# A vision tower on one core: the first block of x loaded alone, weight norms summed by one product, other feature buffers in the first steps, and attention's head in a new order

**Trace summary.** How to read it: one execution, slowest core, us unless ns; L and a number is a source line. 1 busy time by engine, 2 the same in 40 slices (tenths; PEclk the granted TensorE clock), 3 DMA queues, 4 the chain that set the end, 5 groups by cost and what they waited for, 6 DMA issues and landing times.

```text
span 830.6 us, 14451 instructions
## 1 busy us (share of the span) xinstructions
PE 776.8 (94%) x5356; PEld 609.4 (73%) x5357; DVE 528.0 (64%) x976; ACT 413.1 (50%) x554; POOL 117.0 (14%) x140
## 2 busy tenths in 40 slices
PE   2999999999999779989999999999999999997998
PEld 2998999999999436768665667767667667765666
DVE  5689999999998689887288459533333333313333
ACT  3888888897887645533433437322222222221111
POOL 0000000000000001133301111155111111027500
PEclk9999999999999899999999999999999999999999
DMA  9481111112010300502991001151111111113200
GB/s 363 119 246 49 45 50 38 59 33 65 32 63 32 106 1 1 224 30 101 282 273 35 13 24 34 41 142 33 40 37 33 39 38 33 27 36 93 77 19 20
DMA packets 25751, 62.85 MB, mean 76 GB/s; under 512 B 4556, under 2 KB 13024, under 8 KB 25584
## 3 DMA queue, kind: packets, MB, share of 16 engines
q1 hardware_dynamic: 21056, 46.43, 18.5%
q0 software_dynamic: 4224, 10.58, 4.5%
q10 hardware_dynamic: 432, 5.31, 1.6%
HBM read 54.69 MB, written 7.61 MB: 75 GB/s over the span
## 4 chain that ended last, share of the span: by engine, by line
PE 56%; DVE 23%; ACT 12%; issue 6%; DMA 2%; POOL 1%; SPq 0%; DVEq 0%; ACTq 0%; POOLq 0%
PE ps L1767 16%; PE ps L1625 10%; PE ps L1780 9%; PE ps L1646 6%; DVE split L943 5%; ACT split L669 5%; PE ps L1463 4%; ACT feat L660 4%; PE ps L1774 3%; DVE feat L936 3%; PE ps L1583 3%; ACT feat L659 2%; DVE feat L939 2%; DVE turns L935 2%; DVE scratch L1129 1%
## 5 line engine op out<-in xcount | busy, mean ns | idle before, releaser
L1767 PE MATMUL ps<-ex,sx_t 128*128 x600 | 142.5, 379 | 3.7 <-issue 2.5
L1480 PE MATMUL ps<-w,split 128*128 (+1 forms) x1536 | 132.0, 248 | 8.2 <-DVE split L943 8.2
L1480 PEld LDWEIGHTS ps<-w,split 128*128 128x128 f16 x1536 | 127.7, 99 | 12.8 <-issue 9.1
L1463 PE MATMUL ps<-w_tok_sb,feat 128*128 (+1 forms) x704 | 120.3, 332 | 15.4 <-ACT feat L660 15.1
L1463 PEld LDWEIGHTS ps<-w_tok_sb,feat 128*128 128x128 f32 x704 | 116.7, 194 | 15.2 <-issue 15.2
L1625 PE MATMUL ps<-x,sh 128*128 128x512 f16 (+2 forms) x600 | 118.9, 343 | 0.7 <-POOL x L584 0.7
L1767 PEld LDWEIGHTS ps<-ex,sx_t 128*128 128x128 f16 x600 | 58.6, 98 | 61.4 <-issue 8.6
L1377 DVE TENSOR_SCALAR sx_t<-ps 128x256 f16<-128x256 f32 x40 | 17.0, 425 | 133.2 <-PE ps L1760 132.8
L832 ACT ACTIVATE sh_h<-ps,gu_down 128x512 f32<-128x512 f32 x48 | 33.0, 688 | 127.0 <-PE ps L1625 127.0
L1625 PEld LDWEIGHTS ps<-x,sh 128*128 128x128 f16 x600 | 50.6, 99 | 50.6 <-issue 4.6
L879 ACT COPY hid_t<-ps 128x768 f32<-128x768 f32 x40 | 32.0, 799 | 110.8 <-PE ps L1774 110.4
(11 more groups left out here) (217 smaller groups left out, 947.1 us busy)
## 6 DMA issues: line engine op xcount, KB each, us to landing
stage<-gu SPq DMA_DIRECT2D x36, 320.0 KB, 3.0
ex_raw<-gu SPq DMA_DIRECT2D x8, 768.0 KB, 20.5
ex_raw<-gu SPq DMA_DIRECT2D x16, 384.0 KB, 22.7
ex_dn_sb<-ex_dn SPq DMA_DIRECT2D x8, 576.0 KB, 7.6
x_sb<-x_t SPq DMA_DIRECT2D x8, 512.0 KB, 9.8
w_tok_sb<-w_tok ACTq DMA_DIRECT2D x1, 4032.0 KB, 17.5
slots_y<-sy SPq DMA_DIRECT2D x40, 96.0 KB, 1.6
rows_x<-xn POOLq DMA_DIRECT2D x4, 512.0 KB, 3.4
```

Source lines behind the costliest of these rows:

```text
L1463: ins = mm(ps[:, j, 0:D], feat[slot_][:, which, j * P:(j + 1) * P], flat[:, bass.ds((3 * t + i) * 2 * D + which * D, D)], start=first and ...
L1480: ins = mm(ps[:, j, D:2 * D], split[i - 1][:, low, which, j * P:(j + 1) * P], weights(w_low, which), start=False, stop=last and which == 1 ...
L1767: ins = mm(ps[:, 3 * n + q, :], sx_t[n][:, x, k], ex16[:, bass.ds(e * SPLIT + at_, PIECE)], start=m == 0, stop=m == 4)
```

**Timings so far.**

| what | value |
| --- | --- |
| median of 3 runs | 830.71 us (829.38 to 831.42) |
| the profiled execution | 832.49 us, span 830.6 us |
| TensorE matmul busy | 776.8 us (94%) |
| VectorE busy | 528.0 us (64%) |
| ScalarE busy | 413.1 us (50%) |
| mean granted TensorE clock | 0.984 of full speed |

**Reference program.**

```python
def reference(x, cls_tok, freq, W, w_qkv, temp, w_out, b_out, gate_w, shared_*, routed_*):
    # tokens: 6 frequency bands, sine and cosine of every value, one product
    xb = 2.0 * jnp.pi * x[..., None] * freq                       # (4, 3, 512, 192, 6)
    feat = jnp.concatenate([jnp.sin(xb), jnp.cos(xb)], axis=-1)
    h = jnp.einsum('bnf,of->bno', feat.reshape(4, 512, -1), W)    # W is (192, 6912)
    h = concatenate([cls_tok, h], axis=1)
    # attention on the normalised rows
    n = layernorm(h)
    w = (n @ w_qkv).reshape(b, n, 12, 64).transpose(0, 2, 1, 3)
    w_normed = w / max(sqrt(sum(w * w over tokens)), 1e-12)
    Pi = softmax(sum(w_normed ** 2, axis=-1) * temp)              # over the tokens
    dots = einsum('bhn,bhnd->bhd', Pi / (sum(Pi) + 1e-8), w * w)
    h = h + (-(w * Pi) / (1 + dots)) @ w_out + b_out
    # mixture of experts on the normalised rows: SwiGLU experts, router softmax, top 2
    return h + shared_experts(layernorm(h)) / 2 + routed_experts(layernorm(h))
```

**Change tried.** It has four parts, and they meet on the three engines' programs.

1. Loads. The first block of x (with the first step's weights and the frequencies) is loaded alone. ScalarE issues the other token weights only when it has landed; SyncE waits for all of these, then loads the second block of x under a semaphore of its own, then the rest of this half.
2. Token weight norms. The maximum over the partitions, found with a transpose and a trip through DRAM, is replaced by a sum over the partitions: one product of a matrix of ones with the four norms, into free columns of a PSUM bank, after step (1, 0); VectorE copies it.
3. Other feature buffers in trips 0 and 1; in trip 2 the steps are made in the order 2, 1, 0, so that TensorE's first step of trip 2 is the last one made. ScalarE's expert norm pieces 0 and 1 stand behind the sines of (2, 2), pieces 2 and 3 behind those of (2, 1). What SyncE loads behind them is unchanged: reloads of the two staging buffers (each waiting for its norm piece), the second half of x, the constants, then piece 4.
4. Attention's head. The first two groups' statistics are taken in the last trip and both are normalised ahead of the second half's last rows; the first transposes and projections are interleaved otherwise; ScalarE only copies the heads of batch 0 and VectorE squares them; the statistics of group 3 come after the norms of batch 0.

```diff
         def slot_of(trip, i):
-            return (3 * (trip % 2), 1, 2)[i]
+            return ((0, 3, 2), (1, 0, 3))[trip][i] if trip < WARM else (3 * (trip % 2), 1, 2)[i]
+        def place_in_order(trip, i):
+            return 3 * trip + (2 - i if trip == WARM else i)
+        freed_by = {(1, 1): 1, (1, 2): 2, (2, 2): 3, (2, 1): 4, (2, 0): 5, (3, 0): 6}
+        SUMS_AT = 2 * D
...
  # SyncE
             load_x([0], slice(0, HALF), s_x[0])
-            load_x(range(1, XB + 1), slice(0, HALF), s_x[1])
+            sp.wait_ge(s_wtok[2], 16)
+            load_x([1], slice(0, HALF), s_x[3])
+            load_x(range(2, XB + 1), slice(0, HALF), s_x[1])
...
-            spread_peaks(0, s_tpeak, token_peak, token_peaks, s_tpeakd)
             for n in range(2, EARLY_PIECES):
                 sp.wait_ge(s_norm, n - 1)
                 sp.dma_start(stage[:, n % 2], gu_flat[:, n * NORM:(n + 1) * NORM]).then_inc(s_stage[n % 2], 16)
             load_x(range(XB + 1), slice(HALF, NX), s_x[2])
...
  # ScalarE
-            for done, start, end in zip(s_wtok, ends, ends[1:]):
-                act.dma_start(flat[:, start:end], flat_in[:, start:end]).then_inc(done, 16)
+            load_weights(0)
             act.wait_ge(s_own, 1)
             nc.scalar.activation(root[:], half_pi[:], ACT.Sin)
+            act.wait_ge(s_x[0], 16)
+            load_weights(1)
+            load_weights(2)
...
+                    if b == 0:
+                        nc.scalar.activation(w_sb[:, 0, c], head, ACT.Copy, scale=qkv_down[:]).then_inc(s_qe, 1)
+                        continue
...
             sines(1, 1)
+            sines(1, 2)
+            for t in range(WARM + 1):
+                weight_high(t)
+            sines(WARM, 2)
             for piece in range(EARLY_PIECES // 2):
                 norm_piece(piece)
-            sines(1, 2)
-            sines(2, 0)
-            for t in range(WARM + 1):
-                weight_high(t)
+            sines(WARM, 1)
             for piece in range(EARLY_PIECES // 2, EARLY_PIECES):
                 norm_piece(piece)
-            sines(WARM, 1)
+            sines(WARM, 0)
             high_features(WARM, 1)
             for trip in range(WARM, 2 * TRIPLES):
...
-                sines(trip, 2)
+                if trip > WARM:
+                    sines(trip, 2)
                 high_features(trip, 2)
                 if trip == WARM:
                     weight_high(trip + 1)
                 sines(trip + 1, 0)
+                if trip == 2 * TRIPLES - 1:
+                    deviations(0, 0)
+                    deviations(0, 1)
                 for n in range(2):
                     norm_piece(EARLY_PIECES + 2 * (trip - WARM) + n)
...
-            deviations(0, 0)
-            deviations(0, 1)
             half_rows(1)
             norm_columns(0, 0)
+            norm_columns(0, 1)
             attention_columns(0, [0, 1])
...
-            norm_columns(0, 1)
-            for g in range(2, B):
-                attention_columns(0, [2 * g - 2, 2 * g - 1])
-                deviations(0, g)
+            attention_columns(0, [2, 3])
+            deviations(0, 2)
+            attention_columns(0, [4, 5])
+            deviations(0, 3)
...
  # VectorE
             phases(1, 1)
-            dve.wait_ge(s_tsqv, 1)
-            dve.wait_ge(s_tsq, 3)
-            over_partitions(token_norms, token_column, token_row, token_peak, s_tpeak)
             phases(1, 2)
-            phases(2, 0)
-            dve.wait_ge(s_tpeakd, 32)
+            phases(WARM, 2)
+            dve.wait_ge(s_tsum, 1)
+            nc.vector.tensor_copy(token_peaks[:], ps[:, HT_ - 1, SUMS_AT:SUMS_AT + 4]).then_inc(s_tsumd, 1)
+            dve.wait_ge(s_tsumd, 1)
             scales(token_peaks, token_root, token_up, token_down, F_UP, s_tup)
+            phases(WARM, 1)
             for t in range(WARM + 1):
                 weight_low(t)
+            phases(WARM, 0)
...
+                    if trip == 2 * TRIPLES - 1:
+                        dve.wait_ge(s_hrow, HT_)
+                        dve.wait_ge(s_cls, 16)
+                        deviation_inputs(0, 0)
                     low_features(trip, 1)
+                    if trip == 2 * TRIPLES - 1:
+                        deviation_inputs(0, 1)
                 low_features(trip, 2)
...
-            deviation_inputs(0, 0)
-            deviation_inputs(0, 1)
-            dve.wait_ge(s_norm, NORM_PIECES)
-            over_partitions(weight_norms, peak_column, peak_row, peak, s_peak)
             normalise(0, 0)
+            normalise(0, 1)
             other_half_rows(1)
...
+            def first_squares(chunks):
+                for c in chunks:
+                    dve.wait_ge(s_qe, c + 1)
+                    last = nc.vector.scalar_tensor_tensor(out=w_sq[:, 0, c], in0=w_sb[:, 0, c], scalar=1.0, in1=w_sb[:, 0, c],
+                                                          op0=ALU.mult, op1=ALU.mult, accum_out=norm_sq[:, c:c + 1])
+                link(last)
             low_columns(0)
-            normalise(0, 1)
             low_columns(1)
+            dve.wait_ge(s_norm, NORM_PIECES)
+            over_partitions(weight_norms, peak_column, peak_row, peak, s_peak)
             dve.wait_ge(s_hrow, CLS)
-            for g in range(2, B):
-                deviation_inputs(0, g)
+            first_squares([0, 1])
+            deviation_inputs(0, 2)
+            first_squares(range(2, CH))
...
             norms(0)
+            deviation_inputs(0, 3)
             dve.wait_ge(s_peakd, 32)
...
  # TensorE
+                    tokens(0, t, i, slot_of(t, i), t == 0 and i == 0, after_sums=(t, i) == (1, 1))
+                    if (t, i) == (1, 0):
+                        pe.wait_ge(s_tsq, 3)
+                        pe.wait_ge(s_tsqv, 1)
+                        mm(ps[:, HT_ - 1, SUMS_AT:SUMS_AT + 4], ones[:], token_norms[:], start=False, stop=True,
+                           skip_group_check=True).then_inc(s_tsum, 1)
...
-            transposed_tokens(0, 0)
+            transposed_tokens(0, 0, slice(0, TPB))
             pe.wait_ge(s_hrow, 2 * HT_)
...
-            pe.wait_ge(s_xl0, TPB + 1)
-            project(0, [0, 1])
+            pe.wait_ge(s_xl0, TPB)
+            project(0, [0])
+            transposed_tokens(0, 0, slice(TPB, TPB + 1))
+            transposed_tokens(0, 1)
+            project(0, [1])
             project_class()
-            transposed_tokens(0, 1)
             project(0, range(2, CH))
```

More of the change, by code:

```diff
@@ L198, in vit_tower @@
         token_norms, o = at("token_norms", [P, 4], o)
-        token_column, o = at("token_column", [P, BLOCK], o)
-        token_row, o = at("token_row", [P, BLOCK], o)
-        token_peak, o = at("token_peak", [P, 1], o)
         token_peaks, o = at("token_peaks", [P, P // BLOCK], o)
@@ L269, in vit_tower @@
         s_const = sem("constants_loaded")
-        s_x = [sem(f"x_{name}_loaded") for name in ("first_block", "half0", "half1")]
+        s_x = [sem(f"x_{name}_loaded") for name in ("first_block", "half0", "half1", "second_block")]
         s_wtok = [sem(f"w_tok_{name}_loaded") for name in ("first_step", "first_block", "rest")]
@@ L291, in vit_tower @@
         s_tsqv = sem("last_token_weight_norm_taken")
-        s_tpeak = sem("token_weight_peaks_ready")
-        s_tpeakd = sem("token_weight_peaks_moved")
+        s_tsum = sem("token_weight_norms_summed")
+        s_tsumd = sem("token_weight_norm_sums_copied")
         s_tup = sem("token_weight_scale_ready")
@@ L378, in slot_of @@
         def slot_of(trip, i):
-            return (3 * (trip % 2), 1, 2)[i]
+            return ((0, 3, 2), (1, 0, 3))[trip][i] if trip < WARM else (3 * (trip % 2), 1, 2)[i]
+        def place_in_order(trip, i):
+            return 3 * trip + (2 - i if trip == WARM else i)
+        freed_by = {(1, 1): 1, (1, 2): 2, (2, 2): 3, (2, 1): 4, (2, 0): 5, (3, 0): 6}
+        assert WARM == 2
+        SUMS_AT = 2 * D
         def split_no(trip, i):
@@ L647, in _, with load_weights @@
             ends = [0, 2 * D, BANDS * 2 * D, STEPS * 2 * D]
-            for done, start, end in zip(s_wtok, ends, ends[1:]):
-                act.dma_start(flat[:, start:end], flat_in[:, start:end]).then_inc(done, 16)
+            def load_weights(n):
+                act.dma_start(flat[:, ends[n]:ends[n + 1]], flat_in[:, ends[n]:ends[n + 1]]).then_inc(s_wtok[n], 16)
+            load_weights(0)
             act.wait_ge(s_own, 1)
             nc.scalar.activation(root[:], half_pi[:], ACT.Sin)
+            act.wait_ge(s_x[0], 16)
+            load_weights(1)
+            load_weights(2)
             def sines(trip, i):
@@ L656, in sines @@
                     return
-                act.wait_ge(s_turns, 2 * (3 * trip + i) + 2)
+                act.wait_ge(s_turns, 2 * place_in_order(trip, i) + 2)
                 of = feat[slot_of(trip, i)]
@@ L662, in high_features @@
             def high_features(trip, i):
-                act.wait_ge(s_feat, 3 * trip + i + 1)
```

(55 more changed lines are left out.)

**Predicted.** From about 50 us VectorE with ScalarE was taken to bound the first half's trips, TensorE the second half. The terms summed as 830.7 + 5.3 (late piece 4) - 1.5 (head) = 834.5 us, range 827 to 838.

**After the run.** Change in run time: +0.87%.

The new kernel takes 835.76 us (median of 7 runs), the kernel before 829.38 us (median of 7 runs): a ratio of 1.0087, 95% interval 1.0067 to 1.0107, so 7.2 us slower by the ratio. The profiled execution of the new kernel took 835.5 us, at its median; that of the kernel before took 832.49 us, 3.1 us above its median, so the two spans (833.7 and 830.6 us) lie closer together than the medians.

What follows compares the result with a forecast made beforehand.

Steps and rivals of the forecast that it cites:

- The gate: SyncE's loads behind norm piece 1 start near 43.3 us instead of 35.2; piece 4 lands near 67, ScalarE waiting from 57.
- The size of the loss: Trips behind the late piece 4: sines of (3, 1) begin near 68 to 69 us instead of 62.9, costing +5 to +6.
- The prediction's division: From about 50 us VectorE with ScalarE bounds the trips of the first half; TensorE bounds the second half.
- The early start: First block of x lands near 5 us instead of 9.9, TensorE starts near 10; of 5 us about 1 is left.
- The head: Attention's head: transposes and projection begin some 2 us earlier; 0.6 to 1.5 us left, perhaps another half by TensorE's clock.
- the stretch between projection and norms: Attention's head: projection begins some 2 us earlier, norms are ready about 2 us before 291.7.
- The sum: Whole kernel: 830.7 + 5.3 - 1.5 = 834.5 us.
- Two terms: The loss in the trips, +5.3 us, and the gain in attention's head, -1.5 us.
- the sign: Whole kernel: slower by over 0.3%, chance 0.54; within 0.3% 0.17, faster by over 0.3% 0.29.

**Why the prediction was right, and where its terms were off.**

The main cause: ScalarE stood 9.9 us, from 58.1 to 68.0 us, for the fifth piece of expert weights (`norm_piece` 4). That piece is loaded behind the second half of x and the constants (some 4.7 MB), and those loads wait for ScalarE to finish the second norm piece, which the change moved behind the token weights' scale. With SyncE's order alone changed, so that the fifth and sixth pieces are loaded ahead of those 4.7 MB, the wait was gone and the new kernel took 830.07 us instead of 835.76, as much as the kernel before (829.9 in the runs beside it). With the first two norm pieces put into idle time of ScalarE and nothing else moved, it took 825.34 us. With the same two pieces moved late in the kernel before, that kernel took 835.46 us instead of 829.9.

- **The gate.** The prediction said that the large loads would start near 43.3 us instead of 35.2, that the piece would land near 67 us and that ScalarE would arrive at 57 and stand there. The trace has 43.56, 67.98 and 58.1 us. One reading was a little off: 10.8 us is the longest landing among the pieces; the piece that ScalarE waits for took 10.6 us in the kernel before and landed at 58.6 us, for a use at 59.05. So 0.4 us was all the margin that the old order had. The Trainium skill, page "DMA: Bandwidth & Descriptors", section "Queues, rings and completion order", says that descriptors of a ring are consumed in order on each DMA engine; the trace agrees, as the piece issued behind the large loads took 10.6 us to land, and a piece issued just ahead of them 3.0 us.
- **The size of the loss.** +5 to +6 us was forecast, from sines of step (3, 1) (the second step of trip 3, the first sines behind that piece) that begin at 68 to 69 us; they began at 70.3, 7.4 us late, and the token product ended 7.4 us late. The term was mis-sized: behind the landing stand two norm pieces and a weight part, 2.3 us by the trace (67.98 to 70.31), and the landing was a microsecond later than forecast.
- **Why it stays lost.** From 60 to 240 us of the kernel before VectorE was busy 56.4 to 57.4 us of every 60, and TensorE 56.5 to 58.6: neither has time in hand. In all six traces (both kernels and four variants) the token product ended 209.8 to 209.9 us after those sines began, whatever had happened before them. A delay of 4.1 us at the sines, made in the kernel before, was 4.1 us at the product's end. The prediction's division, VectorE and ScalarE as the limit of the first half and TensorE of the second, was not tried by itself.
- **The early start.** TensorE was to start near 10 us and started at 10.9, 4.2 us earlier than before; about 1 us of that was to be left. With only the wait for the late piece removed, by SyncE's order, the token product ended at 270.95 us in the trace, 1.8 us ahead of the kernel before. The rest goes to ScalarE: it idles 4.5 us until the scale is there, then has three weight parts, three sines and four norm pieces before TensorE may start trip 2 (the third group of three steps), and TensorE pauses 4.96 us. With the norm pieces put into the idle time the pause was 2.98 us and 3.15 us of the start were kept. The run times show less of it. The kernel before with the new head alone took 826.62 us; the new kernel, which has the same head, took 825.34 us with the pieces in the idle time (ratios to the kernel before of 0.9948 and 0.994, whose intervals overlap) and 830.07 us with SyncE's order changed. So the front of the change, mended, is worth little at most, and with the pieces left where the change put them it may cost some 3 us by the medians, though the trace of an execution of 825.17 us shows a gain. Why is not shown.
- **The head.** The prediction gave it 1.5 us in all; it is worth 3.5 us from the product's end to the softmax's first reduction, in each of four traces (18.06 to 18.07 us against 21.55), and with the head alone the kernel took 826.62 us against 829.9. The term that was mis-sized is the stretch between projection and norms. The projection does begin 2.15 us earlier (2.88 us after the product's end instead of 5.03), but the logits follow 4.9 us earlier, not 2. Two things changed there, and no run parts them. One is the clock: before, TensorE paused 2.5 us ahead of the transposes and then ran the first projections at the lower clock, 430 ns a product by the starts of their weight loads, with a granted clock of 0.55 from 278 to 284 us; in the new order the pause is 0.45 us, the first five products take 1.24 us together, and the clock is 1.00 from 278 to 290 us. The other is ScalarE, which before copied and squared every head (0.69 and 0.68 us) and now only copies while VectorE squares. The kernel before with the norm pieces moved late has the old order of the head at a better clock (0.80 from 278 to 284 us): its logits came 18.08 us after the product's end, against 18.97 before and 14.04 in the new kernel, so the clock alone need not be the larger part. From the logits to the reduction 1.4 us go again, because VectorE, as the prediction said, has the statistics of the last group there, and then scales and a normalisation: it is busy without a pause until the reduction starts. In a trace whose logits ran at the full clock (ten products in 1.48 us instead of 2.73) the reduction came no earlier, at 18.06 us.
- **The sum.** Forecast +3.8 us, 834.5 us; in the traces +7.4 - 3.5 = +3.9 us at the first reduction, and 835.76 us by the runs. Two terms were too small by some 2 us each and cancelled, so the closeness of the sum is luck, while the sign rests on a mechanism that came as forecast. The medians differ by 6.4 us, more than the traces; the profiled execution of the kernel before was 3.1 us above its own median, which is about that difference, but where it lost them was not tried.

**What to carry to other kernels.**

Before moving a cheap instruction, look for who waits on its semaphore: a queue that loads megabytes behind it moves with it, and whatever is loaded last behind them lands that much later, on an engine that takes its work in order. Read the margin of each load in the trace (landed at 58.6 us, used at 59.05) and count it before the order is changed; read it from that load's own landing time and not from the longest of a group. Work that nothing waits for soon belongs in the idle time of its engine, here the 4.5 us until the scale, and small loads that are needed soon belong ahead of large ones that are not.

**What the runs showed of the hardware.**

- Products behind a pause of TensorE can be slower, but the length of the pause alone does not tell. Behind a pause of 4.96 us 32 products took 8.44 us, behind one of 4.87 us 8.35 us, and behind one of 2.98 us 5.44 us, where 5.39 is usual without a pause; the granted clock of 50 to 60 us was 0.73, 0.78 and 1.00. At trip 3, where 96 products take 8.08 us at the full clock, they took 10.90 us behind a pause of 5.96 us in the new kernel, but also 9.88 us behind one of only 1.84 us in the kernel before (granted clock 0.50 from 72 to 74 us), and 8.08 us behind one of 1.71 us with the norm pieces in the idle time. The Trainium skill, page "TensorE: Matmul & The Clock Gate", section "What's actually happening", gives the two levels as 1.2 and 2.4 GHz; the trace agrees: the projections of 512 columns took 430 ns each where the granted clock was low and 224 ns each (20 in 4.48 us) where it was 1.00, both in the kernel before.
- The lower clock at trip 3 cost the kernel no time that the traces show: these 96 products took 8.08 to 10.90 us, and the token product still ended 209.8 to 209.9 us after the sines of step (3, 1) in every trace.
- Runs of one kernel differ by that clock. In the ten runs with SyncE's order changed the mean granted clock was 0.988 in the three of 825.2 to 825.5 us and 0.981 to 0.984 in the seven of 829.3 to 832.2 us. What decides between them stays open.
- The burst of some 4.7 MB took nearly as long wherever it stood: from the first issue of the second half of x to the landing of the piece behind it 23.4 us before (35.2 to 58.6), 24.4 us in the new kernel (43.56 to 67.98), 22.5 us with the pieces moved late in the kernel before (42.2 to 64.7) and 23.6 us with them in the idle time (33.2 to 56.8).
